# A language-model block on 384 class rows: another order of TensorE's and ScalarE's work between the third scores and the first shared expert product

### What does this kernel compute?

```python
h = tok(x)                                  # embedding; a scan from the end carries the last end symbol's vector
h = h + attn(layernorm(h))                  # attn includes its own residual
h = h + ffn(layernorm(h))                   # ffn includes its own residual

# attn: 8 heads of 16; Q and K are one number per token and head
A = -(Q[:, :, :, None] - K[:, :, None, :]) ** 2
O = softmax(A / d ** 0.5) @ V;   return O @ Wm + input1

# ffn: layernorm h, 8 experts (128 -> 512 -> 128), the best 2 by logits, softmax of their logits as gates
hid = gelu(einsum('nd,edf->nef', hf, W1) + b1, approximate=False)
expert_stack = einsum('nef,efd->ned', hid, W2) + b2
return x + sum(gates * chosen experts)
```

### What was edited?

On PE, the third scores, the second turn and the third turn move up, the arguments and the denominators, numerators and outputs are put in another order, the `keep_busy` matmuls in this stretch have other places, counts and banks, two waits come ahead of them, and the third `turn_rows` goes ahead of the first `down` of expert 0. On ACT, `first_gelu` of the first two tiles is cut in two halves with the next tile's `take_rows` between them, and `high_w1(2)` moves from ahead of Gelu's table to behind `base_rows(1)`. On DVE, the third `double_norm` goes ahead of the second `low_rows`.

```diff
@@ ScalarE
-            def first_gelu(i):
+            def first_gelu(i, chunks):
                 act.wait_ge(first_done, i + 1)
-                for f in range(FT):
+                for f in chunks:
@@ ScalarE
             exps(2, range(PAIRS))
-            high_w1(2)
 
             A(warm2[:], iota_part[:], ACT.Gelu)
             act.wait_ge(small_in, 16 * SMALL)
             take_rows(0)
-            first_gelu(0)
+            first_gelu(0, (0, 1))
             take_rows(1)
+            first_gelu(0, (2, 3))
             base_rows(0)
-            first_gelu(1)
+            first_gelu(1, (0, 1))
             take_rows(2)
+            first_gelu(1, (2, 3))
             base_rows(1)
-            first_gelu(2)
+            high_w1(2)
+            first_gelu(2, range(FT))
             base_rows(2)
@@ VectorE
             low_rows(0)
+            double_norm(2)
             low_rows(1)
-            double_norm(2)
             low_rows(2)
@@ TensorE
             pe.wait_ge(vnum_ready, B * STATES)
-            keep_busy(BK_ARG[0], 1)
+            keep_busy(BK_ARG[0], 2)
             arguments(0, (0, 1, 2))
-
-            keep_busy(BK_MAXT[1], 3)
             scores(2, 0)
-            arguments(0, (3,))
-            keep_busy(BK_MAXT[1], 2)
-            scores(2, 1)
-            keep_busy(BK_MAXT[1], 2)
+
+            keep_busy(BK_MAXT[1], 1)
             turn_rest(1)
             turn_maxima(1)
-            arguments(1, (0, 1, 2))
+            arguments(0, (3,))
+            scores(2, 1)
+            pe.wait_ge(prob_ready, 2)
+            keep_busy(BK_ARG[1], 2)
+            arguments(1, (0, 1))
+
+            pe.wait_ge(negmax_ready, 2 * NT - 1)
+            keep_busy(BK_NUM[0], 1)
+            arguments(1, (2,))
             denominators(0)
+            turn_rest(2)
+            turn_maxima(2)
             arguments(1, (3,))
             numerators(0)
-            turn_rest(2)
-            turn_maxima(2)
+            arguments(2, (0, 1))
+            denominators(1)
             output(0)
-            arguments(2, (0, 1, 2))
-            denominators(1)
+            arguments(2, (2,))
+            numerators(1)
             arguments(2, (3,))
-            numerators(1)
             turn_rows(0)
             output(1)
             denominators(2)
@@ TensorE
             turn_rows(1)
             route(1)
             first_up(1)
+            turn_rows(2)
             down(0, (0,))
-            turn_rows(2)
             route(2)
             first_up(2)
             down(0, (1,))
```

### Where does the old version spend its time?

The page is one execution under the profiler, slowest core; times in us unless marked ns, Lnnn a source line. Parts: engine busy times, 40 slices in busy tenths (PEclk is TensorE's granted clock), DMA queues, the critical chain, the costliest instruction groups (busy, mean ns, idle before and its releaser), DMA issues.

```text
span 86.5 us, 2001 instructions
## 1 busy us (share of the span) xinstructions
PE 76.8 (89%) x728; PEld 65.3 (76%) x728; DVE 52.6 (61%) x165; ACT 48.4 (56%) x119; POOL 21.7 (25%) x60
## 2 busy tenths in 40 slices
PE   3976997999999995799999999999999999999910
PEld 1242464454888894699999899999999999999900
DVE  4799966968256665179781899527040406499840
ACT  0972273980837939669990932909072541288820
POOL 6926209500006074253435050050000000000000
PEclk9998589999999999999999999999999999999999
DMA  0779999943900000000000000000000000027772
GB/s 0 155 174 289 332 365 326 294 94 106 375 4 8 0 8 4 4 0 0 0 0 8 0 0 0 0 0 0 0 8 0 0 0 0 0 71 272 267 282 90
DMA packets 8250, 7.64 MB, mean 88 GB/s; under 512 B 1512, under 2 KB 6320, under 8 KB 8112
## 3 DMA queue, kind: packets, MB, share of 16 engines
q1 hardware_dynamic: 7808, 7.49, 27.5%
q10 hardware_dynamic: 432, 0.01, 0.3%
HBM read 5.40 MB, written 2.11 MB: 87 GB/s over the span
## 4 chain that ended last, share of the span: by engine, by line
PE 78%; ACT 8%; DVE 7%; issue 2%
PE ps L1137 24%; PE ps L1231 9%; PE ps L1118 6%; PE ps L1122 6%; PE ps L1119 6%; PE ps L1021 4%; PE ps L1094 3%; PE ps L1043 3%; PE ps L917 3%; PE ps L1055 3%; ACT hid L564 2%; ACT v_num L537 2%; PE ps L979 1%; PE ps L1083 1%; PE ps L955 1%
## 5 line engine op out<-in xcount | busy, mean ns | idle before, releaser
L1137 PE MATMUL ps<-w_f,hid 128*128 128x128 f32 x192 | 23.0, 275 | 0.0
L1137 PEld LDWEIGHTS ps<-w_f,hid 128*128 128x128 f32 x192 | 22.5, 192 | 0.1
L607 ACT ACTIVATE hid<-ps,ffn_cols 128x384 f32<-128x384 f32 x28 | 15.0, 587 | 13.0 <-PE ps L1122 13.0
L858 DVE SCALAR_TENSOR_TENSOR acc<-ps,gate,acc 128x128 f32<-128x128 f32 x21 | 6.3, 345 | 13.1 <-PE ps L1137 13.1
L442 POOL TENSOR_TENSOR w_lo<-w_f,w_hi 128x512 fp32r<-128x512 f32 x7 | 8.9, 1274 | 14.7 <-ACT w_hi L518 12.3
L1118 PE MATMUL ps<-hn_hi,w_hi 128*128 128x384 f32 x28 | 10.0, 358 | 0.0
L1119 PE MATMUL ps<-hn_hi,w_lo 128*128 128x384 f32 x28 | 9.4, 337 | 0.0
L1122 PE MATMUL ps<-hn_lo,w_hi 128*128 128x384 f32 x28 | 9.4, 337 | 0.0
L917 PE MATMUL ps<-still 128*128 128x512 bf16 x21 | 7.9, 484 | 1.5 <-DVE still L631 1.5
L1231 PE MATMUL ps<-tab,hot 128*128 128x256 f32 x64 | 7.8, 281 | 0.0
L1231 PEld LDWEIGHTS ps<-tab,hot 128*128 128x128 f32 x64 | 7.6, 188 | 0.0
(11 more groups left out here) (183 smaller groups left out, 117.5 us busy)
## 6 DMA issues: line engine op xcount, KB each, us to landing
w_f<-in_w SPq DMA_DIRECT2D x16, 256.0 KB, 5.4
out_y<-w_f SPq DMA_DIRECT2D x6, 256.0 KB, 2.7
cls_all<-cls_dram SPq DMA_DIRECT2D x1, 1024.0 KB, 4.5
out_y<-w_f SPq DMA_DIRECT2D x4, 128.0 KB, 2.4
wm_sb<-in_wm SPq DMA_DIRECT2D x1, 64.0 KB
emb<-in_weight SPq DMA_DIRECT2D x1, 32.0 KB, 2.7
ffn_cols<-in_ffn_columns SPq DMA_DIRECT2D x1, 20.0 KB
ends_i<-in_end_ids ACTq DMA_DIRECT2D x1, 1.0 KB, 2.7
```

Source lines behind the costliest of these rows:

```text
L607: A(hid[:, e % 2, f], ps[:, BK_UP[f], 0:ROWS], ACT.Gelu, bias=b1_col[:, e, f:f + 1]).then_inc(gelu_ready, 1)
L858: V.scalar_tensor_tensor(out=acc[:, i], in0=ps[:, down_bank(e, i), tile_cols(i)], scalar=gate[:, i, e:e + 1], in1=acc[:, i] if e else base ...
L1137: mm = M(ps[:, down_bank(e, i), tile_cols(i)], hid[:, e % 2, f, tile_cols(i)], w2_f[:, e, f], start=(f == 0), stop=(f == FT - 1))
```

### How fast was the old version?

| | us |
|---|---|
| timed runs, median of 3 (lowest to highest) | 88.64 (88.55 to 88.73) |
| the profiled execution's own time | 88.19 |
| its span in the profile | 86.5 |
| PE busy in the span | 76.8 (89%) |
| PE weight loads | 65.3 (76%) |
| DVE busy | 52.6 (61%) |
| ACT busy | 48.4 (56%) |
| POOL busy | 21.7 (25%) |

### Faster or slower?

New time over old: 0.9856, so faster.

| | before | after |
|---|---|---|
| timed runs, median of 4 (lowest to highest), us | 88.59 (88.55 to 88.73) | 87.35 (87.20 to 87.45) |
| ratio after / before, 95% interval | | 0.9856 (0.9838 to 0.9874) |
| the profiled execution's own time, us | 88.19 | 87.36 |
| its span, us | 86.5 | 85.5 |

The kernel is faster by 1.24 us (1.1 to 1.4 by the interval); the forecast was 1.85 us.

What follows compares the result with a forecast made beforehand. TensorE, hardly ever idle from third scores to first shared product, was taken as the bound. Terms 0.8 - 0.1 + 0.55 + 0.58, about 1.85 us, took 88.64 to 86.8 us, expected between 85.8 and 88.0.

Steps and rivals of the forecast that it cites:

- The two router waits: Second and third tiles' router products: rows 0.55 us sooner behind two fewer activations; third's 0.58 us wait covered by `down`.
- The gain from there on: From the first shared product to the end: TensorE is full, so the 1.85 us gain should arrive whole.
- Filler matmuls: First arguments to first denominators: four unread matmuls on `still` remain of seven, so 0.8 us leaves the chain.
- the extra one ahead of the first arguments: Added filler before the first arguments: lies mostly under the wait for the turned rows, charged 0.1 us.
- The order itself: Third scores to first shared product: moving work earlier gains only what leaves TensorE's queue or fills a wait.
- Moving Gelu's table: ScalarE: table moves off a 0.62 us weight conversion, but the router product stood behind the third numerators; counted as nothing.
- The way to the other side: Around the second turn: idle TensorE lowers its clock, costing about 3 us, giving 89.8 us; chance of slower 0.08.

Runs made afterwards that it cites:

- TensorE's new queue alone: Kernel before with only TensorE's new order and filler counts from the first arguments to the third numerators; 88.41 us, ratio 0.9974.
- the loosened transpose wait: Kernel after, first row transpose waiting for 11 exponentials in place of 12; 87.15, 86.92, 86.93 us, ratio 0.9814; a profiled execution 94.25 us.

### Why the prediction came out as it did

The main cause of the measured 1.24 us is the part behind the numerators: the router's rows on ScalarE ahead of half of the activations, and the third row transpose ahead of expert 0's first `down` product. Run without TensorE's new queue, it took 87.55 us against 88.59, 1.04 us less; TensorE's new queue alone took 88.41 us, 0.2 less.

- **The two router waits, forecast 0.55 + 0.58 = 1.13 us: right.** The second tile's wait went from 1.03 to 0.55 us and the third's from 0.58 to nothing; the chain from the first router product to the first shared product shrank by 0.99 us.
- **The gain from there on, forecast to arrive whole: right.** From the first shared product to TensorE's last takes 43.34 us in both traces.
- **Filler matmuls (`keep_busy`, whose results nothing reads), forecast 0.8 us for three fewer between the first arguments and the first denominators, less 0.1 for the extra one ahead of the first arguments: the step that failed.** TensorE's new queue gave 0.2 us in place of 0.7, which is most of the 0.6 us by which the forecast was too high. The stretch ahead of the first arguments, where the extra filler stands, grew by 0.06. The rest is in the stretch from the first arguments to the first router product, whose length in us is, in the profiles of the kernels with either order and either number of fillers (the granted clock is full in this stretch in all of them, and with the part behind the numerators the first entry is 13.27):

| | seven fillers | four fillers |
|---|---|---|
| old order | 13.28 | 12.63 |
| new order | 13.47 | 13.01 |
| new order, last arguments ahead of the second numerators | not run | 12.55 |

Three fillers are worth 0.65 us in the old order, not far from the forecast, and 0.46 in the new, where one of them stands partly under a wait. The order itself was booked at zero, because the queue holds the same work; it costs 0.2 us with seven fillers and 0.38 with four.

- **Why the order costs.** The last pair's arguments went behind the second tile's numerators, so the last exponential begins only when TensorE has nothing else that may run: the first row transpose, which asks for all twelve exponentials, waits 0.67 us. With these arguments moved ahead of the numerators, the stretch fell from 13.01 to 12.55 us and the time from 87.35 to 86.92 us (the intervals of the two ratios overlap, the executions do not). That is as short as the old order with four fillers, so by these profiles, one of each kernel, the place of the last arguments accounts for the whole price of the order. Behind this wait stands a second: the second tile's denominators now precede the first `output`, which ends 8.37 us after the first arguments, against 7.43 in the old order with three fillers taken out. VectorE's first normalised row follows from it, and with the last arguments moved, TensorE waits 0.66 us for that row. What removing this wait would give was not tried.
- **Moving Gelu's table, forecast nothing: right for the change as a whole, not by itself.** With the new queue alone, the weight conversion (0.50 us) and the table (1.28 us) stood on the chain behind the last exponential. The move of the conversion keeps that path off it. Its share alone was not measured; the stretch to the first router product was 0.10 us longer without it (13.11 against 13.01 us).
- **The way to the other side, a fall of TensorE's clock, priced at 3 us: it did not come in the change's four executions,** which took 87.20 to 87.45 us, and the profiled one has full clock through the stretch. Executions 4 to 9 us longer, at a lower mean granted clock, came in variants: two of four with fillers taken out of the old order (91.97 and 93.48 us), one of ten with the new queue alone (97.17 us), and one of four with the loosened transpose wait (94.25 us). None of the 26 executions of the kernel before that were timed with the variants took more than 89.05 us. The forecast's price was too low: the last of the four lost 7 us. Nor was its reason, idle time of TensorE around the second turn, seen: in the one of the four that was profiled, the clock fell at about 20.5 us, just behind the second turn, after 4 us without a gap.

### What carries over to other kernels?

Work cut from a full queue is worth its price only as long as the queue stays full (the same three fillers were worth 0.65 us in one order and 0.46 in another): after a reorder, look at what each engine's last item of a stage releases, and issue first what another engine must still finish (here the last arguments, ahead of numerators that nobody waits for so urgently). In a tile-by-tile hand-over, put the copy that the next matmul needs ahead of work that nothing waits for yet, and give TensorE a product to run under that copy. When a change does two things, run each alone: the half with the long diff was worth 0.2 us here, the short one 1.0.

### What did the runs show of the hardware?

The clock fall within the changed stretch came with no gap in TensorE's work. The windows of the 94.25 us execution (columns: stretch and its length, busy us and count of each engine, granted clock, DMA share, GB/s):

```profile
16.00:18.00 2.00, 2.00 (x11) 0.91 (x10) 1.93 (x5) 2.00 (x8) 0.46 (x1) 1.00 1.04 257
18.00:20.00 2.00, 2.00 (x20) 1.48 (x19) 1.93 (x5) 1.71 (x6) 0.00 (x0) 1.00 0.08 19
20.00:22.00 2.00, 2.00 (x12) 1.00 (x10) 1.52 (x4) 0.70 (x3) 0.00 (x0) 0.61 0.78 324
22.00:24.00 2.00, 2.00 (x18) 1.30 (x22) 0.00 (x0) 1.27 (x3) 0.00 (x0) 0.50 0.50 201
...
36.00:38.00 2.00, 2.00 (x49) 1.68 (x40) 1.23 (x5) 1.14 (x4) 1.42 (x4) 0.62 0.04 8
```

TensorE was busy in all of the 4 us before and while the clock went from 2.4 to 1.2 GHz, and it stayed there until about 37.5 us. From the first scores to 20.4 us the chain runs as in the kernel after, within 0.1 us but for one filler, and there the clock stayed full; the same kernel's other three executions had mean granted clocks of 0.997 to 1.000. So the kernel's own work up to there does not decide it alone. The Trainium skill, "TensorE: Matmul & The Clock Gate", Part 1, ties the half clock to an idle engine. This trace does not agree: TensorE's records fill 2.00 of 2.00 us in each window ahead of the fall.

A second fall, in the head of the kernel, does follow a less busy TensorE. Two windows of the kernel before, and one of the kernel after, whose clock stays full:

```profile
6.00:8.00 2.00, 1.30 (x8) 0.73 (x7) 1.90 (x10) 0.55 (x4) 0.88 (x2) 0.98 0.96 291
8.00:10.00 2.00, 1.92 (x5) 0.76 (x5) 1.93 (x8) 0.68 (x4) 1.10 (x4) 0.50 0.98 315
```

```profile
6.00:8.00 2.00, 1.96 (x8) 0.99 (x8) 1.84 (x9) 0.47 (x2) 0.72 (x2) 1.00 0.97 305
```

All eight profiles of this case divide so: in four, TensorE was busy for 1.18 to 1.30 of the 2 us from 6 to 8 us and the clock stood at 0.50 to 0.60 from 8 to 10 us; in the other four it was busy for 1.96 and the clock stayed full. Why it was less busy there was not looked into, and the change does not touch that part.

In the 94.25 us execution, three arguments took 0.83 us at the lower level in place of 0.48, and the stretch from the first arguments to the first router product 19.8 us in place of 13.0. The long executions were four of 26 with four fillers and none of 40 with seven (those 26 of the kernel before among them). That fewer fillers make the fall more likely is suggested by these counts, not shown.
